# One bank for the half sums of all heads, and fewer turns, in a Sinkhorn attention block on eight cores

**Profiler page.** The page is one execution under the profiler, slowest core; times in us unless marked ns, Lnnn a source line. Parts: engine busy times, 40 slices in busy tenths (PEclk is TensorE's granted clock), DMA queues, the critical chain, the costliest instruction groups (busy, mean ns, idle before and its releaser), DMA issues.

```text
span 656.8 us, 14752 instructions; the slowest of 8 cores (645.1 to 656.8 us)
## 1 busy us (share of the span) xinstructions
PE 553.4 (84%) x5312; PEld 361.6 (55%) x5312; DVE 398.3 (61%) x1456; ACT 395.1 (60%) x1523; POOL 103.5 (16%) x156
## 2 busy tenths in 40 slices
PE   3366679982099999999999999999999899889957
PEld 3253445551086557656775566567755555455536
DVE  4648675785026796569747895687378825762250
ACT  1025667764048766876688579766785788467212
POOL 2201039105820013000120012001200100010020
PEclk9676577995559996999689999997899789979988
DMA  6331110210000110021102110210021000000000
GB/s 194 94 93 51 37 38 1 60 34 33 0 6 16 45 55 24 6 56 30 39 18 56 30 39 18 57 30 1 14 55 32 1 16 2 3 1 15 2 13 14
DMA packets 29257, 21.83 MB, mean 33 GB/s; under 512 B 4969, under 2 KB 27650, under 8 KB 29186
## 3 DMA queue, kind: packets, MB, share of 16 engines
q1 hardware_dynamic: 29186, 20.90, 11.3%
HBM read 8.25 MB, written 1.68 MB: 15 GB/s over the span
## 4 chain that ended last, share of the span: by engine, by line
PE 53%; DVE 9%; ACT 8%; issue 2%; POOL 0%; DVEq 0%; ACTq 0%; POOLq 0%
PE work L630 19%; PE work L730 8%; PE score L620 7%; PE work L741 7%; ACT PL L932 4%; DVE neg_c L1077 4%; PE work L704 3%; PE work L643 3%; ACT G L932 2%; PE work L645 2%; DVE stats_b L1213 1%; PE score L616 1%; PE work L802 1%; PE work L776 1%; DVE y_sb L1246 1%
## 5 line engine op out<-in xcount | busy, mean ns | idle before, releaser
L932 ACT ACTIVATE score<-score,neg_r 128x274 f32<-128x274 f32 x216 | 99.3, 460 | 73.0 <-DVE neg_r L1077 72.7
L1077 DVE TENSOR_REDUCE neg_r<-score 128x1 f32<-128x274 f32 x216 | 87.1, 435 | 79.2 <-PE score L620 65.6
L932 ACT ACTIVATE G<-score,neg_c 128x274 f32<-128x274 f32 x216 | 103.1, 491 | 44.9 <-DVE neg_c L1077 44.7
L620 PE MATMUL score<-k_stack,q_stack 96*128 96x274 bf16 (+1 forms) x384 | 88.0, 304 | 19.2 <-DMA k_stack<-qk_parts 8.7
L1077 DVE TENSOR_REDUCE neg_c<-score 128x1 f32<-128x274 f32 x216 | 84.5, 431 | 7.0 <-PE score L620 6.4
L932 ACT ACTIVATE PL<-score 128x274 f32<-128x274 f32 x216 | 82.7, 422 | 7.2 <-PE score L620 7.2
L630 PE MATMUL work<-PL,w_a 128*32 128x274 f32 x1152 | 76.4, 404 | 0.0
L620 PE MATMUL score<-q_stack,k_stack 99*128 99x274 bf16 x192 | 50.4, 304 | 15.7 <-ACT G L932 12.8
L620 PEld LDWEIGHTS score<-k_stack,q_stack 96*128 96x128 bf16 (+1 forms) x384 | 30.9, 100 | 57.6 <-issue 15.3
L534 POOL TENSOR_TENSOR rstd_b<-mv_b,minus_half 128x3 f32<-128x3 f32 x8 | 7.0, 875 | 345.1 <-DVE mv_b L1219 345.1
L741 PE MATMUL work<-w_sb,gT 128*128 128x192 f32 (+1 forms) x288 | 58.9, 362 | 1.2 <-issue 0.6
(11 more groups left out here) (158 smaller groups left out, 971.2 us busy)
## 6 DMA issues: line engine op xcount, KB each, us to landing
x_sb<-in_x SPq DMA_DIRECT2D x8, 588.0 KB, 3.9
q_stack<-qk_parts SPq DMA_DIRECT2D x48, 72.0 KB, 2.7
k_stack<-qk_parts SPq DMA_DIRECT2D x48, 72.0 KB, 2.6
k_stack<-qk_parts SPq DMA_DIRECT2D x48, 36.0 KB, 2.0
q_stack<-qk_parts SPq DMA_DIRECT2D x48, 36.0 KB, 2.0
out_tokens<-out_sb SPq DMA_DIRECT2D x8, 192.0 KB
tok_w_sb<-in_tok_w SPq DMA_DIRECT2D x1, 576.0 KB
gT<-in_w_fc SPq DMA_DIRECT2D x1, 576.0 KB, 7.9
```

The lines of the kernel that those rows point to most:

```text
L620: last = nc.tensor.matmul(score[ring][:, 0:S], still[:, h, P * c:P * c + P], move[:, h, 0:S], start=True, stop=True)
L932: nc.scalar.activation(dst, score[ring][:, 0:S], ACT.Exp, accum_out=total[:, col:col + 1], **bias).then_inc(score_free[ring], 1)
L1077: nc.vector.tensor_reduce((neg_r, neg_c)[phase][:, col:col + 1], tile[:, 0:S], op=ALU.max, axis=AX_X, negate=True).then_inc(max_ready[phas ...
```

**Timings so far.**

| | us |
|---|---|
| time, median of 3 | 659.92 |
| time, lowest to highest | 659.15 to 686.8 |
| the profiled execution's own time | 658.75 |
| its span on the slowest core | 656.8 |
| TensorE matmul busy | 553.4 (84%) |
| VectorE busy | 398.3 (61%) |
| ScalarE busy | 395.1 (60%) |
| GpSimd busy | 103.5 (16%) |

**Computes.**

```python
h = concatenate([tok(x), txt], axis=1)          # 64 x 274 x 192
h = h + attn(layernorm(h))
h = h + ffn(layernorm(h))

# attn, per head; s = 274
scores = q @ k.T / sqrt(16)
u = v = 0
for _ in range(3):
    u = log_mu - logsumexp(scores + u[:, None] + v[None, :], axis=-1) + u
    v = log_mu - logsumexp(scores + u[:, None] + v[None, :], axis=-2) + v
plan = exp(scores + u[:, None] + v[None, :])
y = concat_heads(s * plan @ v_heads) @ Wo + bo + hidden
return ln_g * normalise(y) + ln_b
# ffn: W1 @ gelu(W0 @ x + b0) + b1, the weights scaled by mixing masks
```

**Change tried.**

- The half sums of all twelve heads are gathered in one PSUM bank of their own, `sums_bank`. For `PL` each tile is one product with 12 weight columns, all but one zero for a full tile. The work ring goes from four banks to three.
- Each half sum is turned once for all heads, by a product with a picking matrix of 12 columns.
- The row scales `a_row` go to DRAM and come back spread over the 16 rows of each head (`store_rows`, `spread_rows`).
- Contexts of two heads share one place of 32 rows; there are two context jobs instead of three, and two products for each output projection instead of three.
- The 18-token jobs of the values and of the FFN's output are split into four column quarters, one in each quarter of the PSUM rows; the FFN's residual is added there by a product with the identity.
- The scale of q goes into its weights; the second and third bf16 parts of q and k are made on GpSimd (`split_left`) instead of VectorE.
- The order of work on all engines is another.

```diff
-NBANK = 4
+NBANK = 3
+HALF_ROUNDS = ((0, 8), (8, 16), (16, TILES))
...
-            def four_heads(job, image, g, matrix, weights, *inputs):
-                bank = work_bank(job, image, *inputs)
-                for i in range(12):
-                    c, j = divmod(i, 4)
-                    k = 9 * g + (8 if c == 2 else 2 * j + c)
-                    last = nc.tensor.matmul(bank[32 * j:32 * j + 32, 0:S], weights(i),
-                                            matrix[:, k, :], start=(c == 0), stop=(c == 2))
-                done(job, image, last)
+            def half_sum(part, matrix, weights, rest_weights):
+                lo, hi = HALF_ROUNDS[part]
+                for k in range(lo, hi):
+                    g, h, c = tile_of(k)
+                    w = rest_weights[:, H * g:H * g + H] if h is None else weights[:, H * c + h, :]
+                    q = k % 4
+                    last = nc.tensor.matmul(sums_bank[32 * q:32 * q + H, 0:S], w, matrix[:, k, :],
+                                            start=(k < 4), stop=(k >= TILES - 4))
+                return last
+            def row_sum(g):
+                for c in range(3):
+                    for j in range(4):
+                        h = 4 * g + j
+                        k = full_tile(c, h) if c < 2 else 9 * g + 8
+                        last = nc.tensor.matmul(sums_bank[32 * j:32 * j + GROUPS, 0:S],
+                                                w_b[:, c, GROUPS * h:GROUPS * h + GROUPS], G[:, k, :],
+                                                start=(g == 0 and c == 0),
+                                                stop=(g == GROUPS - 1 and c == 2))
+                return last
...
-                for c in range(2):
-                    nc.tensor.transpose(bank[:, P * c:P * c + P], rows[:, g, P * c:P * c + P], ident[:])
-                for j in range(4):
-                    last = nc.tensor.matmul(bank[32 * j:32 * j + 32, 2 * P:3 * P:32],
-                                            rows[:, g, 2 * P:SP], ident[:, 0:P:32], start=True, stop=True)
+                for c in range(2):
+                    nc.tensor.matmul(sums_bank[:, TURNED + H * c:TURNED + H * c + H],
+                                     rows[:, P * c:P * c + P], picked[:], start=True, stop=True)
+                for j in range(4):
+                    last = nc.tensor.matmul(sums_bank[32 * j:32 * j + 32, TURNED + 2 * H:TURNED + 3 * H],
+                                            rows[:, 2 * P:SP], picked[:], start=True, stop=True)
...
+            def split_left(n, b):                       # GpSimd
+                wait_read(pool, n, f"QK_{b}")
+                left = qk_left[:, b, :]
+                second, third = (qk_parts[:, i, b, 0:S] for i in (1, 2))
+                pool.tensor_copy(second, left).then_inc(second_ready, 1)
+                pool.wait_ge(second_ready, BLOCKS * n + b + 1)
+                nc.gpsimd.tensor_tensor(third, left, second, ALU.subtract).then_inc(parts_ready, 1)
...
             def one_pass(it):                           # GpSimd
-                residuals(it + 52)
-                add_output_bias(it + 49)
-                rstd("b", mv_b, rstd_b, it + 50)
-                rstd("c", mv_c, rstd_c, it + 50)
-                rstd("f", mv_f, rstd_f, it + 53)
-                if it + 52 == 1:
+                rstd("c", mv_c, rstd_c, it)
+                split_left(it + 3, 0)
+                split_left(it + 3, 1)
+                split_left(it + 3, 2)
+                rstd("f", mv_f, rstd_f, it + 4)
+                add_output_bias(it)
+                rstd("b", mv_b, rstd_b, it + 1)
+                residuals(it + 4)
+                if it + 4 == 1:
                     mix_factors()
                     scale_up(0)
-                if it + 52 == 2:
+                if it + 4 == 2:
                     scale_up(1)
                     scale_down()
...
+            def store_rows(n):
+                sp.wait_ge(a_row_ready, n + 1)
+                sp.dma_start(a_rows_dram[:, :], a_row[:, 0:S]).then_inc(a_row_out, 16)
+            def spread_rows(n):
+                sp.wait_ge(a_row_out, 16 * (n + 1))
+                by_place = a_rows_dram[:, :].rearrange("(j r) s -> r j s", r=32)
+                for part, groups in ((0, (0, 1)), (1, (2, 2))):
+                    for i, g in enumerate(groups):
+                        rows = a_spread[64 * i:64 * i + 64, part, :]
+                        src = by_place[g].unsqueeze(1).to_broadcast([4, D, S])
+                        sp.dma_start(rows, src).then_inc(a_spread_in, 16)
...
+                if t == 2:                              # ffn_down, the 18 tokens
+                    for q in range(4):
+                        nc.tensor.matmul(bank[32 * q:32 * q + 32, 0:QUARTER], ident[0:REST, 0:32],
+                                         h2b_sb[0:REST, 2, QUARTER * q:QUARTER * q + QUARTER],
+                                         start=True, stop=False)
+                    for c in range(HC):
+                        for q in range(4):
+                            last = nc.tensor.matmul(bank[32 * q:32 * q + REST, 0:QUARTER],
+                                                    gT[:, c, 2 * P:S],
+                                                    w1_sb[:, c, QUARTER * q:QUARTER * q + QUARTER],
+                                                    start=False, stop=(c == HC - 1))
```

More of the change, by code:

```diff
@@ L92 @@
 )
-AHEAD, BEHIND = 53, 0
+AHEAD, BEHIND = 5, 0
 class Schedule:
@@ L190, in early_fusion_kernel @@
         sigma_rest = sb("sigma_rest", [P, GROUPS])
[L191 to L199, removed]
-        ln_row = sb("ln_row", [P, S])
-        a_row = sb("a_row", [P, GROUPS, SP])
-        v_w = sb("v_w", [P, GROUPS, 12, 32])
-        ctxT = sb("ctxT", [P, GROUPS, S])
+        inv_kappa = sb("inv_kappa", [P, 2, 3 * H])
+        pick = sb("pick", [P, H])
+        pick_row = sb("pick_row", [P, H])
+        row_pad = sb("row_pad", [P, 1])
+        w_a = [sb(f"w_a_{i}", [P, 2 * H, H]) for i in ("first", "second")]
+        w_a_rest = [sb(f"w_a_rest_{i}", [P, 16 * GROUPS]) for i in ("first", "second")]
+        w_b = sb("w_b", [P, 3, 13 * GROUPS])
+        w_b2 = sb("w_b2", [P, 3 * H])
+        recip36 = sb("recip36", [P, 3 * H])
+        sums = sb("sums", [P, SP])
+        ln_row = sb("ln_row", [P, S])
+        a_row = sb("a_row", [P, SP])
+        a_spread = sb("a_spread", [P, 2, S])
+        v_w = sb("v_w", [P, 2 * H, 32])
+        v_w_rest = sb("v_w_rest", [P, H, D])
+        ctxT = sb("ctxT", [P, 2, S])
         y_sb = sb("y_sb", [P, 3, E])
@@ L634, in half_sum, with full_tile @@
[L634 to L641, removed]
+            def full_tile(c, h):
+                return 9 * (h // 4) + 2 * (h % 4) + c
+            def half_sum(part, matrix, weights, rest_weights):
[7 more added lines that the diff above has]
+                return last
@@ new lines, in turn, with h4 @@
+                last.then_inc(turned_done, 1)
+            def h4(n, part):
+                if not live(n):
+                    return
+                if part == 0:
+                    if n == 0:
+                        pe.wait_ge(vector_prep, VECTOR_PREPS)
+                    wait_some(pe, half_read, 3 * n)
+                    pe.wait_ge(first_weights, 2 * n + 1)
+                if part == 2:
+                    pe.wait_ge(first_weights, 2 * n + 2)
+                last = half_sum(part, PL, w_a[0], w_a_rest[0])
+                if part == 2:
+                    last.then_inc(half_done, 1)
@@ new lines, in t4, with h5, t5 @@
+            def t4(n):
+                if live(n):
+                    pe.wait_ge(half_read, 3 * n + 1)
+                    turn(sums, pick)
+            def h5(n, g):
+                if not live(n):
+                    return
+                if g == 0:
+                    pe.wait_ge(half_weights, n + 1)
+                last = row_sum(g)
+                if g == GROUPS - 1:
+                    last.then_inc(half_done, 1)
+            def t5(n):
+                if live(n):
+                    pe.wait_ge(a_row_ready, n + 1)
+                    turn(a_row, pick_row)
@@ new lines, in h6, with t6, pair_tile @@
+            def h6(n, part):
+                if not live(n):
+                    return
+                if part == 0:
+                    pe.wait_ge(second_weights, n + 1)
+                last = half_sum(part, PL, w_a[1], w_a_rest[1])
+                if part == 2:
+                    last.then_inc(half_done, 1)
+            def t6(n):
+                if live(n):
+                    pe.wait_ge(half_read, 3 * n + 3)
+                    turn(sums, pick)
+            def pair_tile(h, c, pair):
+                if c == 2:
+                    return 9 * (pair // 2) + 8, v_w_rest[:, 2 * pair:2 * pair + 2, :]\
+                        .rearrange("p h d -> p (h d)")
+                return full_tile(c, h), v_w[:, H * c + h, :]
@@ new lines, in context @@
+            def context(n, part):
```

(160 more changed lines are left out.)

585 lines of the change are left out of this document (257 added, 328 removed).

**Outcome.** The edit saved 5.0% of the run time.

The changed kernel takes 628.0 us (median of four runs, 622.3 to 629.9) against 659.9 us: a ratio of 0.950, 95% interval 0.942 to 0.958. It is 31.9 us faster, and 6 us above the top of the range.

A forecast was written before the change was run, and what follows sets the result against it. TensorE was taken to bound the middle of the kernel. From 660 us, 63 for its shorter list and 25 for the wait were subtracted and 20 for exposed latencies added: 592 us, between 572 and 622.

The forecast's parts named there:

- 63 us less of TensorE's list, worth nearly one for one: Sum over eight images of TensorE work saved, 63 us, shortening the time nearly equally except at pipeline fill and drain.
- Turns: Turns of `sums` and `a_row`, together 48 us for 72, become 24 in two passes of 1.1 us: 22 us less.
- the 18-token product of the FFN: This 20.4 us product becomes about 450 short ones at 31 ns, 14 us: 6 us less.
- that of the values: The 18-token product at the values, also split into short products: some 3 us less.
- half sums and contexts: Half sums over PL go from 36 products to 27, 19 us less; contexts from nine rounds to eight, 4 us less.
- The output projection: Loses one of three products, on the full tiles and on the rest: 9 us less.
- TensorE bounds the middle of the kernel: In 75 us of the middle TensorE is busy for 72.55 us, ScalarE 54.12, VectorE 53.50, so TensorE's list sets the time.
- The wait of 26.8 us gone, 25 us expected: TensorE's single wait for the first FFN's scaled weights disappears through GpSimd's new order and the later FFN: about 25 us less.
- 20 us for exposed latencies: 20 us added for the serial turn chain, GpSimd splitting, one bank fewer, row scales through memory, VectorE's and ScalarE's latencies.
- The strongest way to the other side: GpSimd ahead of every image's scores and the single sums bank stall TensorE 11 us an image: about 665 us; no separate chance.

**Why the prediction was right in its direction and wrong in its size.**

**The main cause of the gain.** The kernel is 31.9 us faster, and the larger part of it is one wait that is gone: TensorE no longer stands still once for 26.8 us, until GpSimd has scaled the first FFN's weights. With this scaling moved ahead of the first image's output statistics in the kernel before, and nothing else changed, the median over all cores and executions fell from 652.3 to 619.2 us; the changed kernel's is 616.9 us. The time, which is that of the slowest core, fell from 659.1 to 640.1 us at the median (runs from 627.2 to 641.8), because in four of five executions two neighbouring cores had clocks of 0.848 to 0.871, where the others had 0.882 to 0.900. So the wait is worth 19.1 us on the slowest core and 33.1 us on the median one.

The second cause is TensorE's shorter list, most of all its turns, which took 47.9 us and take 20.8 us. Doing the remaining turns twice, 20.8 us of products, made the changed kernel 17.3 us slower, so a microsecond of turns costs 0.8 us, and the 27.1 us taken away are worth about 22 us by this estimate. The two causes together, 41 us on the slowest core, are more than the gain, so a part was given back. It shows between the second and the seventh image's row scales, clear of both ends: there the median core took 315.1 us instead of 330.8 us, 15.8 us less, though its TensorE was busy for 28.0 us less.

**63 us less of TensorE's list, worth nearly one for one: the step that failed.** As a sum over the jobs it was nearly right, with its terms off: the changed jobs shrank by 60.9 us. Turns lost 27.1 us (22 expected), the 18-token product of the FFN 11.9 us (6), that of the values 5.9 us (3), half sums and contexts 15.2 us (23). The output projection lost 0.8 us where 9 were expected: it has a third fewer products, but on the slowest core each takes 414 ns instead of 332 ns, and some of them stand where the granted clock is 0.50; on the core with the highest clock (0.878) they took 22.8 us instead of 27.5 us. But TensorE's busy time fell by 39.9 us, from 553.4 to 513.5 us, and not by 63 us. Of the 21.0 us between, 14.6 us are time in which records of several lines overlapped, so that taking one away freed nothing, and 6.4 us are what the untouched products cost more on balance (all score products 162.9 us, now 176.0 us; the embedding 39.2 us, now 46.6 us; the FFN's first product 62.1 us, now 47.3 us). The prediction took each group's busy time for time of TensorE and set nothing aside for this.

**TensorE bounds the middle of the kernel: half right.** The prediction read this from one stretch of 75 us in which TensorE was busy for 72.6 us. It holds where the turns stand, though a turn also stands in a serial chain, and no run separates the two. It fails in the phase of column maxima. There, doing every full score product twice, 192 products more, gave 617.2 and 624.1 us, not above the changed kernel. In that phase the pace is ScalarE's, a tile each 0.47 us, and as TensorE's list gets lighter, TensorE merely waits more: in the middle of the kernel, on the slowest cores, 13.8 us for ScalarE's exponentials of this phase after 6.7 us.

**The clock, for which nothing was set aside.** In five of the eight images the clock is at its lower level (1.2 GHz) behind the phase of column maxima, in which TensorE is broken up by waits of 0.18 us: in one image TensorE was busy for 2.4 to 3.4 us of each 4 us, at 2.4 GHz, and then ran at 1.2 GHz for some 10 us; in another image it did so for more than 24 us. The page "TensorE: Matmul & The Clock Gate" of the Trainium skill puts it, in the first part, on the clock gate, as "the default state is throttled, and activity releases the throttle"; these rows fit that. When the column scores were done twice, the median clocks of the dies were 0.879 and 0.882 instead of 0.856 and 0.857, with no loss of time. That idle time lowered the clock in the changed kernel is what this run makes likely; it is not shown on one chip.

**The wait of 26.8 us gone, 25 us expected: right that it goes, and why, and on most cores in its price.** With the scaling moved in the kernel before, the stage up to the second image's row scales is 24.4 us shorter on the median core; on the slowest core, with its low clock, 16.0 us (197.9 after 213.9 us). The place matters: when the scaling stood one step earlier still, ahead of a residual sum, 13.8 us were gained, as the delay moved through GpSimd's and SyncE's fixed lists and came back as a wait of 16.7 us for a stack.

**20 us for exposed latencies: too small.** Besides the wait that went, 30.5 us of new idle time came into TensorE's span (107.1 us in all, after 103.4 us). With that the account of the two slowest cores closes: 39.9 us less busy (63 expected), 26.8 us of the wait (25), 30.5 us of new idle time (20) make the 36.2 us between the profiled spans, where 68 were forecast. The list is the larger miss. Of the new idle time, 10 us are for stacks of k, but with the splitting ahead of the weights' scaling these waits fell by 10.5 us and the kernel still took 627.3 us: others took their place. The trip of the row scales through memory is part of it: VectorE waited for it for 12.4 us, because the store stood behind other transfers in SyncE's list, six stackings last, and in the image looked at was issued 10.9 us after the scales were ready. Stored ahead of these stackings, the wait is 0.5 us and the kernel took 621.1 us; 6.9 us, within the scatter of the two. The tail was no loss: from the last row scales to the end it is 46.5 us, after 49.0 us.

**The strongest way to the other side** was GpSimd in every image's path. It did not come: GpSimd is busy for 129 us of 621, and no large wait of TensorE names it. Its sum does not come out either: 11 us in each of eight images on top of the forecast would be 680 us and not 665.

What stays open: why the first row scales come 17 us later than before (133.96 after 116.89 us), why less of the records overlaps, and how much of what was given back is clock and how much ScalarE's pace.

**What to carry to other kernels.**

A share of busy time of 97% over a whole pass says that an engine bounds most of it, not each phase. Before a saving is counted, look in which phase the product stands: double the work of that phase alone, and see if the time moves. The busy time of a line is not yet time of its engine: where records of several lines overlap, take the fall of the whole busy time, here 39.9 us for 60.9 us of jobs. And what a single long wait is worth has to be tried, with the cause moved to two places, since in fixed in-order lists the delay may come back on another engine: 26.8 us of waiting were worth 13.8 us with the cause at one place, and 19.1 us (slowest core) or 33.1 us (median core) at another. With a metric of the slowest core, look at the median core too, or a kernel's gain is hidden by the clock of one pair of cores.

**What the runs showed of the hardware.**

- Cores that run one program in one execution differ by their granted clock. With the FFN's wait taken out of the kernel before, core 1 took 638.3 us at a mean clock of 0.851 and core 2 619.1 us at 0.898: about 4 us for each 0.01.
- The low clock came in pairs: in four of five executions of this kernel exactly two neighbouring cores (4 and 5, 0 and 1, 2 and 3, 0 and 1) had clocks of 0.848 to 0.871, the others 0.882 to 0.900. The fifth execution had no such pair and took 627.2 us instead of 637.1 to 641.8 us.
- Products added where TensorE would have waited cost nothing: 192 score products, 19.3 us more busy time in their group, and runs of 617.2 and 624.1 us beside 622.3 to 629.9 us without them.
